# Attention sums with the edge weights stationary on TensorE, and the first casts of the adjacency matrix in pairs

## The chip, the core and the metric

The kernel runs on one core of a Trainium2 chip. The metric is the device time of one execution in microseconds (us), lower is better. TensorE is called PE here, VectorE DVE, ScalarE ACT, GpSimd POOL and SyncE SP, as the profile does.

## The reference

Four graph layers over 4096 nodes of 128 features, each added to its input and normalised by row. The change lies in the first one, an attention layer with two heads:

```python
conv = jnp.einsum('nd,hdf->hnf', x, kernels)                  # h = 2 heads, f = 64
a_self = jnp.einsum('hnf,hf->hn', conv, att_kernels[:, :F])
a_neigh = jnp.einsum('hnf,hf->hn', conv, att_kernels[:, F:])
scores = jax.nn.elu(a_self[:, :, None] + a_neigh[:, None, :], alpha=1.0)
mask = jnp.exp(adj * NEG_BIG) * NEG_BIG                       # an entry of adj that is 0 masks
p = jax.nn.softmax(scores + mask[None, :, :], axis=-1)
out = jnp.einsum('hnm,hmf->hnf', p, conv)
...
x = _layernorm(x + _L0_gnn_ref(...), axis=-1)                 # then layers L1, L2, L3
```

`x` is 4096x128 and `adj` 4096x4096, both float32; `adj` holds zeros and ones.

## The kernel before

**Units.** The 4096 target nodes are two blocks of 2048 (`BLOCKS`, `BW`). For one block and one head the sum over the 4096 source nodes goes in 32 tiles of 128. A tile of one head in one block is a *unit*, 128 in all (`UNITS`). A unit n holds a matrix of 128 source nodes by 2048 target nodes of unnormalised fp32 weights in `xring`, a ring of four. The units of a block are ordered as one half of the tiles with the first head, all tiles with the other head, and the other half with the first head. These stretches are the six *segments* of 16, 32, 16, 16, 32 and 16 units; `STARTS` and `STOPS` are their first units and ends.

**Work of a unit.** ACT computes exponentials into `ering` (L659, L662), DVE makes the raw weights (L908) and multiplies by the mask what PE has not masked (L918). For the first 1024 (even n) or 512 (odd n) of the 2048 columns the mask goes in through PE: ACT turns mask bits into `comp` (L629, for two units at a time), ACT seeds PSUM banks 0 to 3 (L646), and PE adds a matmul with a large diagonal (L452, fp8 in, two or one matmul of 512 columns). `mask(n + AHEAD)`, four units ahead, stands before `weigh(n)` in PE's program. The first `PLAIN` units have no part on PE; before unit `PLAIN`'s mask PE primes three banks (L446). ACT handles `comp` of units n + 2 and n + 3 before its exponentials of the even unit n.

**The product.** `weigh(n)` (L465) multiplies the unit by `convx`, 64 features of 128 source nodes and a column of ones: `convx` (128x65) is stationary and the weights stream past in four matmuls of 512 columns. Each fp32 matmul is two passes in the profile, each with its own weight load. The sums, 65 rows by 2048 targets, stay in PSUM banks 4 to 7 over a segment. At its end ACT copies them to `oT` (`sums`, L676, four copies); two units later PE transposes them back in four groups of four, one group before each of four units (`back`, L478, through bank 3), and ACT copies each group to `att` or `att_part` (`take`, L687), six to nine units behind the end. DVE's `finish` divides by the sum in the 65th column and adds to `xn`.

**What arrives.** The fp32 matrix `adj` is cast to fp8 in DRAM by 16 casts of POOL (`cast`, L373, two DMAs each, 512 columns of `adj` for one block). SP then loads each with a transposing DMA into `mring`, a ring of `MS` = 4 (L296); one load serves four tiles. Cast k for k = 1, 2, 3 waits for load k - 1; the later ones wait for a count of units (`CAST_AT`). So units 0 to 3 need load 0, units 4 to 7 load 1, and so on to 15.

**Ahead and behind.** A prologue on PE transposes `x` (L417), makes the features (L397) and four self terms (L406, `self_terms`, two in the midst of the prologue and two near its end). Behind the 128 units PE begins the second layer (`members`, L495), whose first products run between the last transposes; its later tiles wait for the first layer's normalised rows (`parts1_ready`).

Of the kernel before, what the change touches and what calls it, by code (L numbers as in the profile page):

```python
# [21 lines left out]
def build(nc, x, adj, att_w, att_v, w2, w3, w3_self, out):  # L22
# [29 lines left out]
    PW = max(PART)  # L52
    PLAIN = 6
    AHEAD = 4
# [9 lines left out]

    BACK_AT, TAKE_AT, FINISH_AT, SCALE_AT = 2, 6, 10, 9
    STATS_AT, NORMALISE_AT, LOW_AT = (15, 23), (25, 33), (30, 39)
# [12 lines left out]
    with ctx:  # L79
# [14 lines left out]
        comp = sb("comp", [P, CB, PW], int16)  # L94
        oT = sb("oT", [FX, BW])
        att = sb("att", [P, BT, FX])
# [109 lines left out]
        acc_copied = sem("acc_copied")  # L206
        back_made = sem("back_made")
        back_taken = sem("back_taken")
        added = sem("added")
# [71 lines left out]
        def _(sp):  # L281
# [6 lines left out]
            def load_mask(k):  # L288

                b, q = divmod(k, LOADS)  # L290
                sp.wait_ge(cast_done[k], 32)
                if k >= MS:
                    used = max(n for n in range(UNITS) if load_of(n) == k - MS) + 1
                    sp.wait_ge(p_made, used)
                    sp.wait_ge(comp_made, used // 2 - COMP_FIRST)
                sp.dma_start_transpose(mring[:, k % MS, :, :],  # L296
                                       adj_pairs[b * BW:(b + 1) * BW, q * P * LOAD:(q + 1) * P * LOAD]
                                       ).then_inc(mask_loaded[k % MS], 16)
# [66 lines left out]
        def _(pool):  # L365
# [9 lines left out]
            for k in range(BLOCKS * LOADS):  # L375
                if 1 <= k < MS:
                    pool.wait_ge(mask_loaded[k - 1], 16)
                if k >= MS:
                    pool.wait_ge(p_made, CAST_AT[k - MS])
                cast(k)  # L380
# [3 lines left out]
        def _(pe):  # L384
# [15 lines left out]

            def self_terms(half):

                pe.wait_ge(xT_copied, NG if half else 2)
                for q in range(2):
                    r = 2 * half + q
                    last = nc.tensor.matmul(ps[:, 6 * (1 - half) + q, :], v_wide,  # L406
                                            xT_all[:, r * GW:(r + 1) * GW], start=True, stop=True)
                last.then_inc(ea_summed, 1)

            for r in range(NG):  # L410
                if r == 3:
                    self_terms(0)
# [12 lines left out]
            self_terms(1)  # L425
            pe.wait_ge(diag_ready, 1)
            nc.tensor.matmul(ps[:, 3, P:P + 4], ones_f[0:4, :], m_diag[:], start=True, stop=True,
                             skip_group_check=True).then_inc(top4_ready, 1)

            pe.wait_ge(conv_copied, NG)  # L430
# [25 lines left out]
            def weigh(n):  # L456
# [5 lines left out]
                for r in range(ROUNDS):  # L462
                    if n and n in STARTS:
                        pe.wait_ge(acc_copied, ROUNDS * (STARTS.index(n) - 1) + r + 1)
                    last = nc.tensor.matmul(ps[0:FX, 4 + r, :], convx[:, u, h, :],  # L465
                                            xring[:, n % XB, r * GW:(r + 1) * GW],
                                            start=n in STARTS, stop=n + 1 in STOPS)
                    if n + 1 in STOPS and r < ROUNDS - 1:
                        last.then_inc(acc_done, 1)
                last.then_inc(pv_done, 1)  # L470

            def back(g, r, bank):

                pe.wait_ge(acc_copied, ROUNDS * g + r + 1)
                if bank == 3 and g + r:
                    pe.wait_ge(back_taken, ROUNDS * g + r)
                for i in range(GT):
                    last = nc.tensor.transpose(ps[:, bank, i * P:i * P + FX],  # L478
                                               oT[:, (r * GT + i) * P:(r * GT + i + 1) * P], ident_f[0:FX, 0:FX])
                last.then_inc(back_made, 1)  # L480

            for n in range(UNITS):
                if n + AHEAD < UNITS:
                    mask(n + AHEAD)
                for g in range(SEGMENTS - 1):
                    if 0 <= n - STOPS[g] - BACK_AT < ROUNDS:
                        back(g, n - STOPS[g] - BACK_AT, 3)
                weigh(n)
# [27 lines left out]
            pe.wait_ge(parts1_ready, 2)  # L516
            pe.wait_ge(back_taken, ROUNDS * (SEGMENTS - 1))
            for r in range(ROUNDS):
                members(0, 2 * r, 2 * r + 2)
                back(SEGMENTS - 1, r, 4 + r)  # L520
            members(0, 2 * ROUNDS, BT).then_inc(l1_begun, 1)
            pe.wait_ge(l1_loaded[1], 16)
            pe.wait_ge(back_taken, ROUNDS * SEGMENTS)
            pe.sem_inc(passed, 1)
# [89 lines left out]
        def _(act):  # L614
# [64 lines left out]
            def take(g, r, bank):  # L679


                b, k = divmod(g, len(WIDTHS))
                act.wait_ge(back_made, ROUNDS * g + r + 1)
                if r == 0 and g > 1:
                    act.wait_ge(added, FREED[g])
                into = att if k else att_part
                nc.scalar.activation(into[:, r * GT:(r + 1) * GT, :],  # L687
                                     ps[:, bank, :].rearrange("p (i c) -> p i c", c=P)[:, :, 0:FX],
                                     ACT.Copy).then_inc(back_taken, 1)

# [31 lines left out]
            for half in range(2):  # L722
                act.wait_ge(ea_summed, half + 1)
                bank = 6 * (1 - half)
# [7 lines left out]
            for n in range(UNITS):  # L732
# [4 lines left out]
                for g in range(SEGMENTS - 1):  # L737
                    if n == STOPS[g] + AHEAD - 1:
                        sums(g)
                    if 0 <= n - STOPS[g] - TAKE_AT < ROUNDS:  # L740
                        take(g, n - STOPS[g] - TAKE_AT, 3)
                for g in range(BT // LT):
# [3 lines left out]
            sums(SEGMENTS - 1)  # L746
            for r in range(ROUNDS):
                take(SEGMENTS - 1, r, 4 + r)
            for g in range(BT // LT, NT // LT):
# [68 lines left out]
        def _(dve):  # L818
# [150 lines left out]
            def finish(g, k, t0, t1, base):  # L969
# [213 lines left out]
```

## Time and profile before

| | us |
|---|---|
| median of 3 runs | 1001.5 (1000.11 to 1001.86) |
| profiled execution, its own time | 1002.31 |
| its span in the profile | 1000.3 |
| PE busy | 894.0 |
| DVE busy | 657.9 |
| ACT busy | 574.4 |
| product passes L465, 1024 | 468.6 |
| weight loads of L465, 1024 | 141.5 |
| return transposes L478, 96 | 10.1 |

The attention layer takes the first 584 us of the span. The durations that the profile gives for matmuls overlap: a pass's own duration includes the time until its results are out, so what a pass costs is read from the distance between starts.

### The profile page before, as it was taken

The numbers are of one execution on the slowest core, as the hardware profiler recorded it, in microseconds if no ns is written. First come the engines' busy times: TensorE is split into PE (matmuls) and PEld (weight loads), VectorE is DVE, ScalarE is ACT, GpSimd is POOL, SyncE is SP. The second block draws the span as 40 slices with busy tenths as digits, with TensorE's granted clock in tenths as the row PEclk, the third lists the DMA queues.
The fourth block names the chain that finished last, engine by engine and source line by source line (L and its number), as shares of the span: only waits on it lengthen the run. The fifth ranks groups of instructions, "written<-read, shape, count | busy, mean of one in ns | idle before, by whom it ended". The sixth has DMA issues, their size and how long they took to land.

```text
span 1000.3 us, 10746 instructions
## 1 busy us (share of the span) xinstructions
PE 894.0 (89%) x3792; PEld 421.1 (42%) x3792; DVE 657.9 (66%) x1054; ACT 574.4 (57%) x708; POOL 28.0 (3%) x36
## 2 busy tenths in 40 slices
PE   7446799999999998999999998999999999999950
PEld 5112233333333332333333367888555554555530
DVE  4836699999999999999999954545333232101038
ACT  2425799999999998999999632221213223010123
POOL 0000010010000100000000000000000000000000
PEclk9777899999999999999999999999999999999985
DMA  8879599989832997238000013566648474746302
GB/s 136 83 85 126 62 77 85 117 84 73 92 84 47 126 67 56 50 77 211 1 0 0 1 53 90 131 161 168 140 113 162 92 168 90 162 112 141 84 1 84
DMA packets 269643, 92.29 MB, mean 92 GB/s; under 512 B 198880, under 2 KB 269216, under 8 KB 269216
## 3 DMA queue, kind: packets, MB, share of 16 engines
q1 hardware_dynamic: 235904, 74.75, 33.9%
q0 software_dynamic: 33280, 16.78, 23.6%
q8 instruction: 26, 0.43, 0.2%
q10 hardware_dynamic: 416, 0.20, 0.1%
q14 instruction: 17, 0.14, 0.0%
HBM read 89.59 MB, written 18.91 MB: 108 GB/s over the span
## 4 chain that ended last, share of the span: by engine, by line
PE 69%; ACT 11%; DMA 10%; DVE 6%; issue 4%; POOL 0%; DVEq 0%; ACTq 0%; POOLq 0%
PE ps L465 30%; PE ps L552 22%; PE ps L495 10%; DMA adj<-in_adj 7%; ACT ering L662 4%; PE ps L452 3%; ACT ering L659 3%; DMA mring<-adj 3%; DVE xring L908 1%; PE ps L573 1%; PE ps L574 1%; ACT comp L629 1%; ACT xn L701 1%; ACT oT L676 1%; DVE xring L1144 1%
## 5 line engine op out<-in xcount | busy, mean ns | idle before, releaser
L465 PE MATMUL ps<-xring,convx 128*65 128x512 f32 x1024 | 468.6, 602 | 15.9 <-DVE xring L918 11.7
L908 DVE SCALAR_TENSOR_TENSOR xring<-ea_row,floor_r,ering 128x2048 f32<-128x2048 f32 x128 | 300.4, 2347 | 49.7 <-ACT ering L662 38.8
L465 PEld LDWEIGHTS ps<-xring,convx 128*65 128x65 f32 x1024 | 141.5, 140 | 282.5 <-issue 251.3
L918 DVE TENSOR_TENSOR xring<-xring,mring 128x1024 f32<-128x1024 f32 (+2 forms) x128 | 194.6, 1521 | 0.0
L662 ACT ACTIVATE ering<-ea_row,e_bias,sc 128x1024 f32<-128x1024 f32 (+2 forms) x128 | 188.5, 1474 | 0.8 <-DVE xring L908 0.7
L659 ACT ACTIVATE ering<-ps,e_bias,sc 128x1024 f32<-128x1024 f32 x122 | 120.0, 984 | 16.4 <-PE ps L452 9.9
L779 ACT ACTIVATE xring<-ps 128x512 f32<-128x512 f32 x16 | 9.6, 597 | 195.7 <-PE ps L552 195.7
L495 PE MATMUL ps<-parts_a,stream 128*128 128x257 f16 x1024 | 116.1, 276 | 4.7 <-DVE parts_a L963 4.7
L552 PE MATMUL ps<-stream,ea_row 128*128 128x512 fp8e4 x512 | 113.0, 380 | 0.0
L552 PE MATMUL ps<-stream,parts_a 128*128 128x512 fp8e4 x512 | 113.0, 380 | 0.0
L495 PEld LDWEIGHTS ps<-parts_a,stream 128*128 128x128 fp8e4 x1024 | 100.7, 99 | 19.6 <-issue 5.8
L646 ACT ACTIVATE ps<-ea_row 128x1024 f32<-128x1024 f32 x122 | 99.4, 814 | 4.2
L629 ACT ACTIVATE comp<-mring 128x1024 int16<-128x1024 int16 x61 | 63.7, 1044 | 44.1 <-DMA mring<-adj 44.1
L452 PE MATMUL ps<-comp,ident_big 128*128 128x512 fp8e4 x183 | 60.7, 387 | 25.5 <-ACT ps L646 25.5
L701 ACT ACTIVATE xn<-xn,shift_n,rstd 128x128 f32<-128x128 f32 (+1 forms) x96 | 39.6, 483 | 76.0 <-DVE shift_n L956 76.0
L1070 DVE TENSOR_SCALAR convx<-ps 128x512 f32 (+1 forms) x8 | 5.5, 692 | 110.5 <-PE ps L574 110.5
L552 PEld LDWEIGHTS ps<-stream,parts_a 128*128 128x128 f16 x512 | 50.2, 98 | 57.0
L552 PEld LDWEIGHTS ps<-stream,ea_row 128*128 128x128 f16 x512 | 50.1, 98 | 57.1
L963 DVE SCALAR_TENSOR_TENSOR parts_a<-xn,parts_a (+2 forms) x12 | 10.5, 872 | 72.7 <-ACT parts_a L708 72.7
L452 PEld LDWEIGHTS ps<-comp,ident_big 128*128 128x128 bf16 x183 | 17.6, 98 | 82.7 <-issue 79.9
L373 POOL DMA_DIRECT2D adj<-in_adj x32 | 27.8, 872 | 354.2 <-DVE xring L918 279.6
L573 PE MATMUL ps<-xring 128*128 128x128 f32 x128 | 25.0, 277 | 1.5 <-ACT xring L782 1.5
(121 smaller groups left out, 404.0 us busy)
## 6 DMA issues: line engine op xcount, KB each, us to landing
adj<-in_adj POOLq DMA_DIRECT2D x32, 512.0 KB, 17.3
stream<-adj SPq DMA_DIRECT2D x7, 2048.0 KB, 9.2
ea_row<-a_rows SPq DMA_DIRECT2D x3, 1024.0 KB, 5.3
xn<-in_x SPq DMA_DIRECT2D x4, 512.0 KB, 9.5
stream<-adj SPq DMA_DIRECT2D x2, 1024.0 KB, 5.6
out<-xn SPq DMA_DIRECT2D x8, 256.0 KB, 2.1
mring<-adj SPq DMA_TRANSPOSE x16, 6.0
stream<-adj SPq DMA_TRANSPOSE x16, 9.7
```

Source lines behind the costliest of these rows:

```text
L452: last = nc.tensor.matmul(ps[:, bank + i, :], ident_big[:], comp_j[:, (n // 2) % CB, cols, n % 2], start=False, stop=True, skip_group_chec ...
L465: last = nc.tensor.matmul(ps[0:FX, 4 + r, :], convx[:, u, h, :], xring[:, n % XB, r * GW:(r + 1) * GW], start=n in STARTS, stop=n + 1 in S ...
L495: last = nc.tensor.matmul(ps[:, 4 * slot + e, 0:2 * D + 1], stream[:, slot, t, first:first + 2 * P - 1:2], parts_a[:, t, :], start=t == 0, ...
L552: last = nc.tensor.matmul(ps[:, slot, :], parts[:, t, half * D:(half + 1) * D], stream_j[:, slot, t // 2, :, t % 2], start=t == 0 and half ...
L573: nc.tensor.matmul(ps[:, 4 + slot, cols], xT[:, slot, cols], w[:, 0, :], start=True, stop=False)
L629: nc.scalar.activation(comp[:, c % CB, :], mask_bits[:, load_of(n) % MS, unit(n)[2] // 2 % LOAD, 0:PW], ACT.Copy, scale=-1.0, bias=float(O ...
L646: nc.scalar.activation(ps[:, bank:bank + part // GW, :].rearrange("p b n -> p (b n)"), ea_row[:, unit(n)[1], 0:part], ACT.Copy).then_inc(s ...
L659: nc.scalar.activation(ering[:, n % EB, 0:part], ps[:, bank:bank + part // GW, :].rearrange("p b n -> p (b n)"), ACT.Exp, bias=e_bias[:, h ...
L662: nc.scalar.activation(ering[:, n % EB, part:BW], ea_row[:, h, part:BW], ACT.Exp, bias=e_bias[:, h, u:u + 1], scale=sc[:, h, u:u + 1]).the ...
L701: last = nc.scalar.activation(node, node, ACT.Identity, scale=rstd[:, at + i:at + i + 1], bias=shift_n[:, at + i:at + i + 1])
L908: nc.vector.scalar_tensor_tensor(out=xring[:, n % XB, :], in0=ea_row[:, h, :], scalar=floor_r[:, h, u:u + 1], in1=ering[:, n % EB, :], op0 ...
L918: nc.vector.tensor_tensor(rest, rest, mask_j[:, load_of(n) % MS, u // 2 % LOAD, part:BW, n % 2], ALU.mult).then_inc(p_made, 1)
```

## The change

Two things change. First, in `weigh` the 128x128 blocks of the unit's weights become the stationary operand and `convx` streams past with 65 columns: 16 matmuls a unit instead of 4. The sums then lie by row, 128 target nodes by 65, four tiles in a bank. `back`, `oT` and `take` go, and `sums` copies straight into `att` or `att_part`; `finish`, the next segment and the second layer wait for those copies. Second, cast 1 waits for the third load of `x` instead of mask load 0, loads 0 and 1 wait for cast 1, casts 2 and 3 both follow load 1, and loads 2 and 3 wait for cast 3. `PLAIN` grows from 6 to 8. The self terms are issued one by one near the end of the prologue, in banks 6, 7, 0 and 1.

```diff
-    PLAIN = 6
+    PLAIN = 8
...
-                sp.wait_ge(cast_done[k], 32)
+                sp.wait_ge(cast_done[k | 1 if k < MS else k], 32)
...
-                if 1 <= k < MS:
-                    pool.wait_ge(mask_loaded[k - 1], 16)
+                if k == 1:
+                    pool.wait_ge(x_loaded[2], 16)
+                if k == 2:
+                    pool.wait_ge(mask_loaded[1], 16)
...
-            def self_terms(half):
-
-                pe.wait_ge(xT_copied, NG if half else 2)
-                for q in range(2):
-                    r = 2 * half + q
-                    last = nc.tensor.matmul(ps[:, 6 * (1 - half) + q, :], v_wide,
-                                            xT_all[:, r * GW:(r + 1) * GW], start=True, stop=True)
-                last.then_inc(ea_summed, 1)
+            def self_terms(r):
+
+                nc.tensor.matmul(ps[:, (6, 7, 0, 1)[r], :], v_wide, xT_all[:, r * GW:(r + 1) * GW],
+                                 start=True, stop=True).then_inc(ea_summed, 1)
...
-                    last = nc.tensor.matmul(ps[0:FX, 4 + r, :], convx[:, u, h, :],
-                                            xring[:, n % XB, r * GW:(r + 1) * GW],
-                                            start=n in STARTS, stop=n + 1 in STOPS)
+                    for i in range(GT):
+                        first = (r * GT + i) * P
+                        last = nc.tensor.matmul(ps[:, 4 + r, i * FX:(i + 1) * FX],
+                                                xring[:, n % XB, first:first + P], convx[:, u, h, :],
+                                                start=n in STARTS and i == 0, stop=n + 1 in STOPS,
+                                                skip_group_check=True)
...
-            pe.wait_ge(back_taken, ROUNDS * (SEGMENTS - 1))
-            for r in range(ROUNDS):
-                members(0, 2 * r, 2 * r + 2)
-                back(SEGMENTS - 1, r, 4 + r)
-            members(0, 2 * ROUNDS, BT).then_inc(l1_begun, 1)
+            members(0, 0, BT).then_inc(l1_begun, 1)
             pe.wait_ge(l1_loaded[1], 16)
-            pe.wait_ge(back_taken, ROUNDS * SEGMENTS)
+            pe.wait_ge(acc_copied, ROUNDS * SEGMENTS)
...
-                if g:
-                    act.wait_ge(back_made, ROUNDS * g)
+                b, k = divmod(g, len(WIDTHS))
+                if g > 1:
+                    act.wait_ge(added, FREED[g])
+                into = att if k else att_part
...
-                    nc.scalar.activation(oT[:, r * GW:(r + 1) * GW], ps[0:FX, 4 + r, :], ACT.Copy
+                    nc.scalar.activation(into[:, r * GT:(r + 1) * GT, :],
+                                         ps[:, 4 + r, 0:GT * FX].rearrange("p (i c) -> p i c", c=FX), ACT.Copy
                                          ).then_inc(acc_copied, 1)
...
-                    dve.wait_ge(back_taken, ROUNDS * g + t1 // GT)
+                    dve.wait_ge(acc_copied, ROUNDS * g + t1 // GT)
```

PE's program at the first change of segment, before. L452 is the mask, L465 the product, L478 a return transpose; the first L465 rows shown belong to unit 16.

```order
97 L465 MATMUL ps<-xring,convx 65x512 [waits acc_copied,conv_scaled,p_made]
98 L465 MATMUL ps<-xring,convx 65x512 [waits acc_copied] x3
99 L452 MATMUL ps<-comp,ident_big 128x512 [waits seeded,comp_made]
100 L465 MATMUL ps<-xring,convx 65x512 [waits p_made]
101 L465 MATMUL ps<-xring,convx 65x512 x3
102 L452 MATMUL ps<-comp,ident_big 128x512 [waits seeded,comp_made]
103 L452 MATMUL ps<-comp,ident_big 128x512
104 L478 MATMUL ps<-ident_f,oT 128x65 [waits acc_copied]
105 L478 MATMUL ps<-ident_f,oT 128x65 x3
106 L465 MATMUL ps<-xring,convx 65x512 [waits p_made]
```

The same place after; L462 is now the product and L447 the mask.

```order
92 L462 MATMUL ps<-convx,xring 128x65 [waits acc_copied,conv_scaled,p_made]
93 L462 MATMUL ps<-convx,xring 128x65 x3
94 L462 MATMUL ps<-convx,xring 128x65 [waits acc_copied]
95 L462 MATMUL ps<-convx,xring 128x65 x3
96 L462 MATMUL ps<-convx,xring 128x65 [waits acc_copied]
97 L462 MATMUL ps<-convx,xring 128x65 x3
98 L462 MATMUL ps<-convx,xring 128x65 [waits acc_copied]
99 L462 MATMUL ps<-convx,xring 128x65 x3
100 L447 MATMUL ps<-comp,ident_big 128x512 [waits seeded,comp_made]
101 L462 MATMUL ps<-convx,xring 128x65 [waits p_made]
102 L462 MATMUL ps<-convx,xring 128x65 x15
103 L447 MATMUL ps<-comp,ident_big 128x512 [waits seeded,comp_made]
```

The transposes between mask and product are gone, and a unit is 16 short matmuls where it was 4 long ones.

SP's program at the start, before: each load waits for its own cast.

```order
2 L296 DMA_TRANSPOSE mring<-adj 128x2x2048 [waits cast_done0]
3 L296 DMA_TRANSPOSE mring<-adj 128x2x2048 [waits cast_done1]
4 L317 DMA a_rows<-stream 64x128 [waits eaT_ready]
5 L296 DMA_TRANSPOSE mring<-adj 128x2x2048 [waits cast_done2]
6 L304 DMA ea_row<-a_rows 128x2048 [waits a_saved]
7 L296 DMA_TRANSPOSE mring<-adj 128x2x2048 [waits cast_done3]
```

And after:

```order
2 L293 DMA_TRANSPOSE mring<-adj 128x2x2048 [waits cast_done1] x2
3 L314 DMA a_rows<-stream 64x128 [waits eaT_ready]
4 L293 DMA_TRANSPOSE mring<-adj 128x2x2048 [waits cast_done3]
5 L301 DMA ea_row<-a_rows 128x2048 [waits a_saved]
6 L293 DMA_TRANSPOSE mring<-adj 128x2x2048 [waits cast_done3]
```

Loads 0 and 1 now go together behind cast 1, loads 2 and 3 behind cast 3.

## Rows read from the trace of the kernel before

**Rows 1.** The page: PE's busy time, and granted clock in 40 slices, tenths.

```profile
PE 894.0 (89%) x3792; PEld 421.1 (42%) x3792; DVE 657.9 (66%) x1054; ACT 574.4 (57%) x708; POOL 28.0 (3%) x36
...
PEclk9777899999999999999999999999999999999985
```

**Rows 2.** Groups by form: line, engine, operation, shapes, count, busy us, mean ns.

```profile
L465 PE MATMUL ps<-xring,convx 128*65 128x512 f32 x1024 | 468.6, 602 | 15.9 <-DVE xring L918 11.7 <-ACT oT L676 4.2
```

**Rows 3.** Timeline of PE, a quiet stretch: start us, duration us, what, count.

```profile
205.27 3.60 PE L465 MATMUL ps<-xring,convx 128*65 128x512 f32 x8
208.71 0.38 PE L452 MATMUL ps<-comp,ident_big 128*128 128x512 fp8e4 x1
...
212.78 0.59 PE L465 MATMUL ps<-xring,convx 128*65 128x512 f32 x1
```

**Rows 4.** Timelines of DVE and of ACT behind a change of segment.

```profile
143.52 2.34 DVE L908 SCALAR_TENSOR_TENSOR xring<-ea_row,floor_r,ering 128x2048 f32<-128x2048 f32 x1
...
150.85 2.34 DVE L908 SCALAR_TENSOR_TENSOR xring<-ea_row,floor_r,ering 128x2048 f32<-128x2048 f32 x1
...
141.47 2.02 ACT L676 ACTIVATE oT<-ps 65x512 f32<-65x512 f32 x4
...
144.33 1.21 ACT L659 ACTIVATE ering<-ps,e_bias,sc 128x1024 f32<-128x1024 f32 x1
...
151.49 1.19 ACT L659 ACTIVATE ering<-ps,e_bias,sc 128x1024 f32<-128x1024 f32 x1
```

**Rows 5.** Timeline of PE, first change of segment (units 15 to 19).

```profile
137.49 3.60 PE L465 MATMUL ps<-xring,convx 128*65 128x512 f32 x8
...
142.19 3.62 PE L465 MATMUL ps<-xring,convx 128*65 128x512 f32 x8 [0.67 <-ACT oT L676]
...
149.73 0.41 PE L478 MATMUL ps<-ident_f,oT 65*128 65x65 f32 x4
149.98 3.60 PE L465 MATMUL ps<-xring,convx 128*65 128x512 f32 x8
...
155.32 0.44 PE L478 MATMUL ps<-ident_f,oT 65*128 65x65 f32 x4 [1.53 <-ACT att_part L687]
```

**Rows 6.** Timeline of PE in a later layer, products with 128x128 fp32 blocks stationary.

```profile
722.50 0.39 PE L573 MATMUL ps<-xring 128*128 128x128 f32 x2
...
724.06 0.39 PE L574 MATMUL ps<-xring 128*128 128x128 f32 x2
```

**Rows 7.** The chain that ended last, its start: start us, duration us, what.

```profile
2.24 20.93 DMA adj<-in_adj
...
23.19 7.43 DMA mring<-adj
...
31.77 17.89 DMA adj<-in_adj
...
74.24 5.82 DMA mring<-adj
```

**Rows 8.** Windows: us, engines' busy us (count), PEclk, DMA share, GB/s.

```profile
30.91:49.68 18.77, 9.05 (x16) 2.61 (x16) 16.52 (x9) 8.51 (x5) 1.73 (x2) 0.64 0.84 56
...
140.00:148.00 8.00, 7.33 (x19) 2.28 (x18) 8.00 (x5) 7.94 (x11) 1.69 (x2) 1.00 1.18 86
```

**Rows 9.** Timeline of PE at the start: units 4 and 9.

```profile
85.37 5.26 PE L465 MATMUL ps<-xring,convx 128*65 128x512 f32 x8
...
114.95 3.60 PE L465 MATMUL ps<-xring,convx 128*65 128x512 f32 x8
```

**Rows 10.** Timeline of PE and DVE at the end of the attention layer.

```profile
583.84 1.05 PE L495 MATMUL ps<-parts_a,stream 128*128 128x257 f16 x8
...
586.72 0.70 DVE L976 TENSOR_TENSOR att<-att,att_part 128x520 f32<-128x520 f32 x1 [8.82 <-ACT att L687]
...
600.23 7.25 PE L495 MATMUL ps<-parts_a,stream 128*128 128x257 f16 x64 [1.07 <-DVE parts_a L963]
...
611.07 11.15 PE L495 MATMUL ps<-parts_a,stream 128*128 128x257 f16 x85 [3.59 <-DVE parts_a L963]
```

More of the change, by code:

```diff
@@ L63, in build @@
     NORM = 6 + 3 * NEWTON
-    BACK_AT, TAKE_AT, FINISH_AT, SCALE_AT = 2, 6, 10, 9
+    FINISH_AT, SCALE_AT = 10, 9
     STATS_AT, NORMALISE_AT, LOW_AT = (15, 23), (25, 33), (30, 39)
@@ L94, in build @@
         comp = sb("comp", [P, CB, PW], int16)
-        oT = sb("oT", [FX, BW])
         att = sb("att", [P, BT, FX])
@@ L206, in build @@
         acc_copied = sem("acc_copied")
-        back_made = sem("back_made")
-        back_taken = sem("back_taken")
         added = sem("added")
@@ L399, in features @@
                 last.then_inc(conv_made, 1)
-            def self_terms(half):
-                pe.wait_ge(xT_copied, NG if half else 2)
-                for q in range(2):
-                    r = 2 * half + q
-                    last = nc.tensor.matmul(ps[:, 6 * (1 - half) + q, :], v_wide,
-                                            xT_all[:, r * GW:(r + 1) * GW], start=True, stop=True)
-                last.then_inc(ea_summed, 1)
+            def self_terms(r):
+                nc.tensor.matmul(ps[:, (6, 7, 0, 1)[r], :], v_wide, xT_all[:, r * GW:(r + 1) * GW],
+                                 start=True, stop=True).then_inc(ea_summed, 1)
             for r in range(NG):
-                if r == 3:
-                    self_terms(0)
                 pe.wait_ge(x_loaded[r // 2], 16)
@@ L424, in _ @@
             nc.tensor.transpose(ps[0:4, 3, 0:P], m4[:], ident_f[:]).then_inc(m4_turned, 1)
-            self_terms(1)
+            self_terms(0)
             pe.wait_ge(diag_ready, 1)
@@ L428, in _ @@
                              skip_group_check=True).then_inc(top4_ready, 1)
+            for r in range(1, ROUNDS):
+                self_terms(r)
             pe.wait_ge(conv_copied, NG)
@@ L470, in weigh @@
                 last.then_inc(pv_done, 1)
[L472 to L480, printed above, removed]
             for n in range(UNITS):
@@ L484, in _ @@
                     mask(n + AHEAD)
-                for g in range(SEGMENTS - 1):
-                    if 0 <= n - STOPS[g] - BACK_AT < ROUNDS:
-                        back(g, n - STOPS[g] - BACK_AT, 3)
                 weigh(n)
@@ L675, in sums @@
                         act.wait_ge(pv_done, STOPS[g])
-                    nc.scalar.activation(oT[:, r * GW:(r + 1) * GW], ps[0:FX, 4 + r, :], ACT.Copy
+                    nc.scalar.activation(into[:, r * GT:(r + 1) * GT, :],
+                                         ps[:, 4 + r, 0:GT * FX].rearrange("p (i c) -> p i c", c=FX), ACT.Copy
                                          ).then_inc(acc_copied, 1)
[L679 to L689, printed above, removed]
             def normalise(chain, steps, normed, nth, high, parts, t0, tiles, piece=None, at=0):
@@ L722, in _ @@
             for half in range(2):
-                act.wait_ge(ea_summed, half + 1)
+                act.wait_ge(ea_summed, 2 * half + 2)
                 bank = 6 * (1 - half)
@@ L739, in _ @@
                         sums(g)
-                    if 0 <= n - STOPS[g] - TAKE_AT < ROUNDS:
-                        take(g, n - STOPS[g] - TAKE_AT, 3)
                 for g in range(BT // LT):
@@ L746, in _ @@
             sums(SEGMENTS - 1)
-            for r in range(ROUNDS):
-                take(SEGMENTS - 1, r, 4 + r)
             for g in range(BT // LT, NT // LT):
```

## The prediction, made before the changed kernel was run

> **What bounds the kernel now.** I read the page first, then the groups by form, then the timelines. The page [rows 1] shows TensorE (PE) busy for 894.0 of 1000.3 us; the groups [rows 2] show that 1024 passes of the attention product (L465) make 468.6 us of that. The PE timeline in a quiet stretch [rows 3] gives the beat: a unit's 8 passes take 3.44 us (205.27 to 208.71), so 0.430 us a pass of 512 columns; one mask matmul adds 0.21 us and two add 0.43. A pair of units takes 212.78 - 205.27 = 7.51 us with no idle time. VectorE (DVE) needs 150.85 - 143.52 = 7.33 us for a pair when it never waits, ScalarE (ACT) 151.49 - 144.33 = 7.16 us [rows 4]. So PE sets the pace, with 0.2 and 0.35 us of slack behind it. Three engines almost level: a dearer product shows in full, a cheaper one would give 0.2 us a pair before DVE took over.
>
> From unit 9 (114.95) to the first L495 behind the last unit (583.84) [rows 9, 10] are 468.9 us. Its 119 units of 3.44 us are 409.4, its 171 mask matmuls of 0.2155 us 36.8; 22.7 us are neither. Most of it sits at the five changes of segment: 20 groups of return transposes and the waits around them.
>
> **The product, turned round.** Before: 4 matmuls a unit, each in two passes of 512 columns, stationary 128x65. After: 16 matmuls, 32 passes of 65 columns, stationary 128x128 of fp32. Streamed columns alone would cost 65/512 x 0.430 = 0.055 us a pass, 1.75 us a unit, half of now. But each pass needs its weights loaded. The nearest rows are the fp32 products L573 and L574 [rows 6]: stationary 128x128, 16 passes; 722.50 to 724.06 are 14 passes, 0.1114 us each. Their stream of 128 columns is 0.1075 us by the same rate, so the pass is at or just above what its load takes, and I take the load as the limit: 0.1114. Bounds: below, 0.107, if what is over the stream is no part of the load; above, 0.118, as the transposes L478 with 65 columns, four from 149.73 to 149.98 and so 0.0625 each [rows 5], stand 0.007 over their stream and a doubled fixed part may come on top. Ordinary value: 32 x 0.1114 = 3.565 us a unit against 3.44, so +0.125. A mask matmul behind a unit starts when the last short stream is over (0.057) and covers the load of the next unit's first block, which gives back 0.054 a masked unit. Sum over 119 units, 114 of them masked: 14.9 - 6.2 = **+8.7 us**. With 0.107 it is -7.6, with 0.118 +33. The pair then takes 7.65 us: further above DVE's 7.33 and ACT's 7.16, so their slack is 0.3 and 0.5.
>
> What the rows say on hiding: in L573 and L574 load and stream of 128 columns each go in 0.1114 together, so they run beside one another. The Trainium skill's page "TensorE: Matmul & The Clock Gate", Part 3, The mechanism, says a weight load overlaps a running matmul only when it is for other rows of the array, and its section LDWEIGHTS puts 128 columns at 128/1.2 = 107 ns; a full block would then wait for the stream. Rows 6 disagree with the first and agree with the second; the sum by the first is the second rival below.
>
> **The return transposes go.** 20 groups of L478 run inside the loop, 0.25 us each (149.73 to 149.98): **-5.0 us**, all on PE's path. The last four run among L495 and are counted below.
>
> **The change of segment.** Before, unit 16 starts 142.19 - 137.49 = 4.70 us behind unit 15 where 3.87 is usual: 0.83 us for the first copy of four on ACT (L676, four in 2.02 us). At 155.32 PE sits 1.53 us until ACT has taken the transposed sums out of bank 3 [rows 5]. Together 2.36 us of waits. After, nothing goes through bank 3; the one wait left is for the first copy, now 260 columns instead of 512, and ACT gives 4 copies of about 0.3 (L687's shape, 0.39 with its tail) for 4 of 0.48 and 4 of 0.27. ACT still arrives there late by some 0.4 us, so I leave 0.4 to 0.9 a change. That gains 1.5 to 2.0 here. Less the transposes the loop has 22.7 - 5.0 = 17.7 us beyond its work, 3.5 a change, so others carry more than these two waits, and a longer beat of PE lets DVE and ACT catch up on a part of it. I take 1.9 us each, five times: **-9.5 us**, between -5 and -13. The covers: DVE then has weights ready 2 to 4 us ahead of PE by its 7.33 beat, which holds as long as a pair on PE costs over 7.33. What then stays, some 8 us, is normalisation that DVE and ACT do between units.
>
> **The start.** The chain [rows 7] alternates cast, load, cast, load: 20.93, 7.43, 17.89 and so on to a load of 5.82, with 1.1 us between a load's end and the next cast. A cast by itself moves its 1.05 MB written in 18.77 us, 56 GB/s; where two overlap the window of 140 to 148 shows 86 GB/s, hence 12.2 us a cast [rows 8]. So a second cast right behind a first costs 12.2 instead of 17.9, 30 us a pair (24 if both go at that rate, 36 if nothing overlaps). After: cast 1 ends at 23.2 + 12.2 = 35.4; load 0 lands at 42.8, load 1 some 4.8 later at 47.6; casts 2 and 3 are issued 1.1 later and end at 78.7; load 2 lands at 84.6, load 3 at about 92, with the ea_row broadcast between them on SP's queue. What waits: the mask of unit 8 stands ahead of unit 4 on PE and on ACT ahead of unit 6, in both kernels, so units 4 on need load 2. Before, it landed at 80.06 and unit 4 began at 85.37; unit 8 had to wait for load 3 in the same way, one cast and one load later, and unit 9 began at 114.95 [rows 7, 9]. After, unit 4 begins at 84.6 + 5.3 = 89.9, takes 5.5 with a low clock at its start, and units 5 to 8 follow at 3.83: unit 9 at 110.7. Gain **-4.3 us**; 24 us a pair makes it -10, 36 makes it +2. Units 6 and 7 without a mask on PE cost DVE 1.1 and 0.6 us more, hidden while PE catches up. The self terms moved to the end of the prologue, and x's last load slowed by cast 1, have as their cover the 12 us by which load 0 lands later than before.
>
> **The end.** Before, DVE starts the last sums at 586.72, 2.88 us after PE's last product, behind copy, transpose and copy [rows 10]. After, the copy of r = 1 needs only half of the last unit: it is done some 1.2 us before the last product ends. That is 4.1 sooner. PE's own work up to there is 1.0 us less, so the wait of 1.07 us at 600.23 goes, and the second one (3.59 us, to 611.07) ends 4.1 us sooner: **-4.1 us**. The 85 matmuls from 611.07 begin at the low clock and lose about 1.5 us; with a shorter idle time they may not: -0.8.
>
> **Sum** against the profiled execution's 1002.3 us: +8.7 - 5.0 - 9.5 - 4.3 - 4.1 - 0.8 = -15.0, so 987.3; the median of the runs stands 0.8 below that execution, so **986 us**.
>
> **Rivals.** (1) Slower: the pass costs more than 0.1155 us. 3.7 thousand passes of the loop are bound by their load, so 15 us of gain are gone at 4.1 ns more a pass. For it: twice the fixed part of L478 would do; no row has 128 fp32 columns loaded behind a stream of 65. Against: rows 6 hold 0.1114 over 14 passes. At 0.119 it gives 1014. (2) The load isn't hidden by a short stream: 0.1114 + 0.055 a pass, 3.7 thousand times 0.055: +203, 1189 us. Rows 6 speak against it. (3) The clock stays at the lower level. PEclk on the page is 7 tenths in the second to fourth slice, where PE idles between loads, and 9 in the loop [rows 1]: there the clock changes between 1.2 and 2.4 GHz. The 8 passes from 85.37, the first ones at the low level, last 5.26 us where 3.60 is usual [rows 9]. In the new stream columns move for only about half of the time, and no row shows a long stream like that after an idle stretch. If it stayed at 1.2 GHz a pass would be 0.223 us and a pair 15.3 us: 3.85 more a unit, 119 units, some 1450 us. The same page of the Trainium skill, Part 4, says transposes do not count as PE busy in the same way, so what counts there is not plain occupation; no run here shows which way this stream falls. (4) Casts in a pair do not overlap and only the other terms come: 992 to 1000; the change then doesn't do at the start what its words say.
>
> **Chances.** As worked out, 0.60 (972 to 996); (4) 0.09, still faster; near no change 0.04; (1) 0.11; (3) 0.12; (2) 0.04. A measurement of this kernel can tell about 0.2% from no change. Faster: 0.60 + 0.09 = 0.69; same 0.04; slower 0.27. The range runs from 970 (0.107 a pass) to 1015 (most of rival 1), and leaves (2), (3) and the ends out.
>
> **What would show it.** Right: passes of the product 0.111 apart; a pair at 7.65; no idle time four units behind a change of segment; unit 9 near 111; the last wait of L495 ending some 4 us nearer to the last product, 23 us behind it; granted clock 1.0 from 115 on. Wrong: passes 0.116 or more apart, or 0.055 with DVE at its 7.33 beat (then about 965); a clock of 0.5 beyond the first units; the second cast of a pair landing 18 us behind the first.

## The result, and the profile after

The changed kernel takes 1410.01 us, median of 4 runs (1407.38 to 1410.45), against 1001.68 us before (1000.11 to 1003.12): 1.407 times the time, with a 95% interval of 1.4044 to 1.4099. The prediction was 986 us, between 970 and 1015, so it is wrong by 424 us. The profiled execution took 1409.87 us, its span is 1407.9.

Read the clock first. The granted clock is the share of 2.4 GHz at which TensorE runs: 1.00 is 2.4 GHz, 0.50 is 1.2 GHz. From the page of the profile of the kernel after, the line of busy times and the granted clock in 40 slices (answering to [rows 1]):

```profile
PE 1332.8 (95%) x6765; PEld 1165.6 (83%) x6765; DVE 666.8 (47%) x1054; ACT 566.7 (40%) x679; POOL 27.9 (2%) x36
...
PEclk9555555555555555555555555555799999999995
```

Before, the clock's line held 7 in slices 2 to 4 and 9 in nearly all others. Now it holds 5 in 27 slices in a row: TensorE runs at 1.2 GHz from 31 us to the end of the attention layer. PE is busy 95% of the span and still at the low clock. In windows over the two stretches of the kernel after (start and end us, length, then busy us and count of PE, PEld, DVE, ACT, POOL, then the granted clock, DMA share and GB/s):

```profile
31.00:1000.00 969.00, 941.86 (x4290) 911.71 (x4291) 510.03 (x348) 467.85 (x470) 24.18 (x28) 0.50 0.33 41
1000.00:1375.00 375.00, 370.72 (x2367) 237.60 (x2364) 114.33 (x508) 74.68 (x155) 0.00 (x0) 1.00 0.55 124
```

The clock is 0.50 for 969 us and goes to 1.00 at 1000.2, just behind the start of the dense matmuls of L480:

```profile
996.79 1.06 PE L462 MATMUL ps<-convx,xring 128*128 128x65 f32 x4
997.65 3.52 PE L480 MATMUL ps<-parts_a,stream 128*128 128x257 f16 x19
```

The PE timeline after shows the beat, where [rows 3] showed it before:

```profile
117.44 6.92 PE L462 MATMUL ps<-convx,xring 128*128 128x65 f32 x32
124.16 0.63 PE L447 MATMUL ps<-comp,ident_big 128*128 128x512 fp8e4 x1
124.58 6.92 PE L462 MATMUL ps<-convx,xring 128*128 128x65 f32 x32
131.30 1.06 PE L447 MATMUL ps<-comp,ident_big 128*128 128x512 fp8e4 x2
132.16 1.17 PE L462 MATMUL ps<-convx,xring 128*128 128x65 f32 x5
```

A pair of units takes 132.16 - 117.44 = 14.72 us, where it was 7.51. The 32 passes of a unit take 6.72 us (117.44 to 124.16). No row shows an idle time of PE ahead of it. Of the last 160 passes, which have no masks between them, the chain that ended last has one piece:

```profile
963.83 34.03 PE ps L462 x160
```

That is 0.213 us a pass. The groups of the kernel after (as [rows 2]) say who waits now:

```profile
L462 PE MATMUL ps<-convx,xring 128*128 128x65 f32 x4096 | 885.8, 415 | 16.3 <-DVE xring L886 16.3
L876 DVE SCALAR_TENSOR_TENSOR xring<-ea_row,floor_r,ering 128x2048 f32<-128x2048 f32 x128 | 300.9, 2351 | 434.3 <-PE ps L462 397.2
L640 ACT ACTIVATE ering<-ps,e_bias,sc 128x1024 f32<-128x1024 f32 x120 | 118.8, 990 | 411.1 <-PE ps L447 411.1
```

In these two lines DVE waits 397 us and ACT 411 us for PE. The work of both is about as long as before (666.8 and 566.7 us busy, where it was 657.9 and 574.4); the loss is PE's.

Where the 407.6 us of span came from, by three marks. Unit 9 starts at 124.58, where [rows 9] had 114.95: +9.6. From there to the first matmul behind the last unit are 997.65 - 124.58 = 873.1 us where it was 468.9: +404.2. The rest takes 1407.9 - 997.65 = 410.3 where it was 416.5: -6.2. So the loop holds the loss, and the start and the end do not.

### The profile page after: what moved, and what is told of

Its sections match the earlier page's. It is cut to its first block, busy times and chain, and to the rows that moved or that the text cites. A ratio compares the mean times of both kernels' runs of the same rounds, so it can differ in the third digit from the quotient of the medians.

```text
span 1407.9 us, 16633 instructions
## 1 busy us (share of the span) xinstructions
PE 1332.8 (95%) x6765; PEld 1165.6 (83%) x6765; DVE 666.8 (47%) x1054; ACT 566.7 (40%) x679; POOL 27.9 (2%) x36
## 4 chain that ended last, share of the span: by engine, by line
PE 91%; DMA 5%; DVE 2%; ACT 1%; SPq 0%; POOL 0%; issue 0%; DVEq 0%
PE ps L462 59%; PE ps L533 16%; PE ps L480 8%; PE ps L447 5%; DMA adj<-in_adj 3%; PE ps L554 1%; PE ps L555 1%; DMA mring<-adj 1%; DMA xn<-in_x 1%; DVE xring L1112 0%; PE ps L543 0%; DVE xn L1083 0%; ACT ering L772 0%; SPq L293 0%; POOL adj L370 0%; DVE xring L1119 0%
## 5 line engine op out<-in xcount | busy, mean ns | idle before, releaser
L462 PEld LDWEIGHTS ps<-convx,xring 128*128 128x128 f32 x4096 | 901.7, 334 | 44.6 <-issue 16.8
L462 PE MATMUL ps<-convx,xring 128*128 128x65 f32 x4096 | 885.8, 415 | 16.3 <-DVE xring L886 16.3
L886 DVE TENSOR_TENSOR xring<-xring,mring 128x1536 f32<-128x1536 f32 (+2 forms) x128 | 196.2, 1533 | 5.5 <-DMA mring<-adj 5.5
L643 ACT ACTIVATE ering<-ea_row,e_bias,sc 128x1536 f32<-128x1536 f32 (+2 forms) x128 | 189.8, 1483 | 11.1 <-DVE xring L876 11.0
L480 PE MATMUL ps<-parts_a,stream 128*128 128x257 f16 x1024 | 114.8, 276 | 0.0
L480 PEld LDWEIGHTS ps<-parts_a,stream 128*128 128x128 fp8e4 x1024 | 100.9, 99 | 13.9
L447 PE MATMUL ps<-comp,ident_big 128*128 128x512 fp8e4 x180 | 101.3, 631 | 1.4 <-ACT ps L627 1.4
L447 PEld LDWEIGHTS ps<-comp,ident_big 128*128 128x128 bf16 x180 | 36.6, 217 | 2.3 <-ACT ps L627 2.3
```

The costliest lines, as they stand in the source:

```text
L447: last = nc.tensor.matmul(ps[:, bank + i, :], ident_big[:], comp_j[:, (n // 2) % CB, cols, n % 2], start=False, stop=True, skip_group_chec ...
L462: last = nc.tensor.matmul(ps[:, 4 + r, i * FX:(i + 1) * FX], xring[:, n % XB, first:first + P], convx[:, u, h, :], start=n in STARTS and i ...
L480: last = nc.tensor.matmul(ps[:, 4 * slot + e, 0:2 * D + 1], stream[:, slot, t, first:first + 2 * P - 1:2], parts_a[:, t, :], start=t == 0, ...
L643: nc.scalar.activation(ering[:, n % EB, part:BW], ea_row[:, h, part:BW], ACT.Exp, bias=e_bias[:, h, u:u + 1], scale=sc[:, h, u:u + 1]).the ...
L886: nc.vector.tensor_tensor(rest, rest, mask_j[:, load_of(n) % MS, u // 2 % LOAD, part:BW, n % 2], ALU.mult).then_inc(p_made, 1)
```

## The experiments

Two questions stood open: which part of the change takes the clock down, and what in that part does. The theory going in: the stream of short products does not bring the clock up, whatever goes before it. The rivals: the new start's idle time does it (so that a push would mend it for good), or the new product is slow by itself.

**1. The start alone.** The old product with the new casts, loads, self terms and `PLAIN` 8; of the edit, the waits of the first casts and loads:

```
-                sp.wait_ge(cast_done[k], 32)
+                sp.wait_ge(cast_done[k | 1 if k < MS else k], 32)
...
-                if 1 <= k < MS:
-                    pool.wait_ge(mask_loaded[k - 1], 16)
+                if k == 1:
+                    pool.wait_ge(x_loaded[2], 16)
+                if k == 2:
+                    pool.wait_ge(mask_loaded[1], 16)
...
```

> The kernel before with the new start alone: casts 0 and 1 in a pair, casts 2 and 3 in a pair, PLAIN 8, self terms late; its product of 512 streamed columns is kept. My sum gives the start -4.3 us, bounds -10 and +2: about 997 us. If the second cast of a pair still takes 18 us the result is 1000 or more. The granted clock of the loop stays at 1.0.

Measured: 995.03 us against 1001.62, ratio 0.9936 (0.992 to 0.9952). The start is a gain of 6.6 us by itself, and the clock in the loop is at its upper level. The chain that ended last, of this run:

```profile
14.72 20.00 DMA adj<-in_adj
...
47.99 28.35 DMA adj<-in_adj
```

The second pair of casts takes 28.35 us. Unit 9 starts at 108.35, where it was 114.95.

**2. The product alone.** The new product with the old casts and loads and `PLAIN` 6; the self terms stay late. Of the edit, one line:

```
-                sp.wait_ge(cast_done[k | 1 if k < MS else k], 32)
+                sp.wait_ge(cast_done[k], 32)
...
```

> The changed kernel with the old start (each cast behind the load before it, PLAIN 6). Theory S, that the loss is the product's sparse stream at the lower clock: the clock stays at 0.5 from the first product on, passes 0.213 us apart, total 1410 give or take 10. Rival, that the new start is to blame (it moves the dense self terms away and leaves PE cold at the first unit): the clock rises as in the kernel before and the total is near 990.

Measured in one execution: 1406.05 us, granted clock 0.5 from 31 us on for 966 us. The product keeps the clock down, with the old start as with the new. A window in the middle of the loop:

```profile
100.00:385.00 285.00, 285.00 (x1299) 276.01 (x1299) 146.00 (x79) 143.71 (x141) 13.86 (x16) 0.50 0.48 45
```

**3. A push ahead of unit 4.** 18 dense matmuls of 512 columns where 3 prime the banks (the same values are written again):

```
-                    for i in range(3):
+                    for i in [0, 1, 2] * 6:
```

> The changed kernel with the three dense 512-column priming matmuls of unit 8's mask written six times over, so 18 in a row at about 0.43 us (7.7 us at the lower clock) just before unit 4. Theory R, the stream is only too sparse to raise the clock and holds it once it is up: clock 1.0 from about 95 us on, passes 0.111 apart, total about 990. Theory S, the stream is too sparse to hold it too: the clock is up for a few us and falls back, total about 1410.

Measured: four executions of 1396.95, 1397.25, 1341.78 and 1150.33 us, median 1369.37. The traced one is the first; its windows:

```profile
92.00:111.00 19.00, 19.00 (x167) 18.53 (x165) 17.12 (x9) 18.87 (x19) 0.00 (x0) 1.00 0.00 1
114.00:300.00 186.00, 186.00 (x848) 180.01 (x848) 99.26 (x54) 95.84 (x95) 7.39 (x9) 0.50 0.51 51
```

The push brings the clock up, and for five units it stays there, with 65 columns a pass. PE's timeline shows both levels, and the place between them:

```profile
103.53 0.38 PE L447 MATMUL ps<-comp,ident_big 128*128 128x512 fp8e4 x1
103.74 3.68 PE L462 MATMUL ps<-convx,xring 128*128 128x65 f32 x32
107.26 0.59 PE L447 MATMUL ps<-comp,ident_big 128*128 128x512 fp8e4 x2
107.69 3.68 PE L462 MATMUL ps<-convx,xring 128*128 128x65 f32 x32
111.21 0.38 PE L447 MATMUL ps<-comp,ident_big 128*128 128x512 fp8e4 x1
112.51 6.48 PE L462 MATMUL ps<-convx,xring 128*128 128x65 f32 x32 [0.92 <-DVE xring L886]
```

At 2.4 GHz the 32 passes take 111.21 - 107.69 = 3.52 us up to the mask that follows. Then PE waits 0.92 us for DVE, which had the scaling of the second head's columns (L859, 2.32 us) to do ahead of unit 9's weights, and the clock, which was at 1.00 up to 113.2 us, is down from there to the end of the loop. The first window has 167 matmuls in 19 us with PE never idle; so the new product is not slow by itself.

**4. The same again.**

> The kicked kernel once more, for a second trace. Its four executions were 1150 to 1397 us apart. If the thin stream only just fails to hold the high level, the clock is up at unit 4 again and falls at another place, with no idle time of PE ahead of the fall; total anywhere between 1000 and 1400. If something in the program takes it down, it falls at 113 us again and the total is 1395.

Measured: 1397.02 us. The clock is at 1.00 from 89.8 to 113.7 and falls at the same place:

```profile
112.69 6.23 PE L462 MATMUL ps<-convx,xring 128*128 128x65 f32 x32 [0.92 <-DVE xring L886]
```

**5. A longer push,** 36 matmuls, which delays PE and was meant to let DVE come first at unit 9:

```
-                    for i in range(3):
+                    for i in [0, 1, 2] * 12:
```

> The kicked kernel with 36 dense matmuls instead of 18, so that unit 4 begins some 4 us later and DVE is ahead at unit 9. In both traces of the kicked kernel the clock fell at 113 us, right behind a wait of PE of 0.92 us for DVE before unit 9. Theory I, a short wait of PE in the thin stream takes the clock down: now it holds until the next wait, at units 79 to 80 (normalisation on DVE), and stays down from there: 4 + 990 + 48 units x 3.67 = about 1170. Theory D, the thin stream loses the level by itself after some time: it falls within some tens of us again, 1340 to 1400.

Measured: 1156.98 (the traced one), 1402.37, 1353.25 and 1400.56 us. That DVE would be ahead was a miss: PE waits the same 0.92 us at unit 9. In the traced execution the clock lives through that wait and stays up to 393.1 us. The two places on PE, and the windows on both sides of the second:

```profile
116.96 3.79 PE L462 MATMUL ps<-convx,xring 128*128 128x65 f32 x32 [0.92 <-DVE xring L886]
...
391.21 0.59 PE L447 MATMUL ps<-comp,ident_big 128*128 128x512 fp8e4 x2
393.78 7.06 PE L462 MATMUL ps<-convx,xring 128*128 128x65 f32 x32 [1.97 <-ACT att_part L659]
```

```profile
90.00:385.00 295.00, 292.18 (x2521) 282.03 (x2519) 283.07 (x160) 273.76 (x276) 20.74 (x24) 1.00 0.83 77
410.00:600.00 190.00, 190.00 (x867) 183.91 (x867) 101.62 (x89) 101.89 (x109) 0.00 (x0) 0.50 0.17 40
```

The clock goes down within a wait of 1.97 us for ACT, at the change of segment at unit 80. So with 65 columns a pass the clock can stay up for 300 us once it is up. All three falls stand in or just behind a short wait, but the wait of 0.92 us had a fall behind it in two traces and none in the third, so the wait alone does not decide it. After the fall PE runs on without idle time and the clock does not come back for 355 us, until the dense matmuls. Of the theory going in, that whatever goes before would not matter, this part is refuted: a push does bring the clock up. It doesn't mend the kernel; it makes its time a matter of where the clock falls.

The traced execution is near the 1170 us of theory I, and the other three are near the 1340 to 1400 of theory D. The executions of the two pushed kernels come in the same three groups: 1397 and 1401, 1342 and 1353, 1150 and 1157 us. An estimate: a unit costs (14.72 - 7.68) / 2 = 3.5 us more at the low clock, so the middle group would have lost the clock some 14 to 16 units behind unit 9, and the fast one some 70 behind it, near unit 80. No trace shows the middle group.

**6. More columns a pass.** Load and stream are what the change altered in the product, so the stream is now varied with the load left alone. Each pass streams 128 columns of the two heads' values, of which 65 are wanted and 63 are thrown away. The weight load is the same; the sums stand 128 apart in the bank. Both heads are scaled in the prologue, as each pass reads columns of both.

```
-                        last = nc.tensor.matmul(ps[:, 4 + r, i * FX:(i + 1) * FX],
-                                                xring[:, n % XB, first:first + P], convx[:, u, h, :],
+                        last = nc.tensor.matmul(ps[:, 4 + r, i * P:i * P + WIDE],
+                                                xring[:, n % XB, first:first + P],
+                                                convx[:, u, :, :].rearrange("p h f -> p (h f)")[:, 2 * h:2 * h + WIDE],
...
```

> The changed kernel with 128 streamed columns a pass instead of 65 (the 63 others are the neighbouring head's and are thrown away), both heads scaled in the prologue. If only the share of time in which columns move matters, the stream is dense: the clock rises within the first units, passes 0.111 apart as in rows 6, total 985 to 995. If it is the weight load of 128 fp32 columns in every pass that keeps the clock down, the clock stays at 0.5 and the total is about 1410.

Measured: 988.01 us (987.13 to 989.29), ratio 0.9867 (0.9849 to 0.9885). Nearly twice the columns, and 422 us less than after. A pass takes 0.1116 us (3.57 for the 32 of a unit without masks), a pair of units 7.79.

**7. The control:** the same kernel with 65 columns, to tell the columns from the other edits (spacing of the sums, scaling in the prologue). The slices of `convx` and of the sums are written for any width from here on.

```
-    WIDE = 128
+    WIDE = 65
...
```

> Control of the run with 128 streamed columns: the same kernel in all else (sums spaced 128 columns apart in the bank, both heads scaled in the prologue), but 65 streamed columns a pass, as in the changed kernel. Theory S, the streamed columns make the difference: the clock stays at 0.5, total about 1405. Rival, the earlier scaling or the spacing did it: total about 985.

Measured in one execution: 1408.79 us, clock 0.5 from 33 to 999 us. The same window of the run with 128 columns and of this one:

```profile
100.00:385.00 285.00, 285.00 (x2453) 277.81 (x2453) 276.18 (x170) 265.67 (x267) 20.79 (x24) 1.00 0.80 81
...
100.00:385.00 285.00, 285.00 (x1298) 275.74 (x1298) 146.11 (x78) 142.69 (x140) 13.82 (x16) 0.50 0.46 42
```

The columns alone make the difference.

**8. 96, 112 and 80 columns.** Fewer for nothing, if the clock still comes up:

> 96 streamed columns a pass. Load-bound still (0.110 a pass, as the kicked run showed at the high level), columns moving for three quarters of the time. If the clock rises: a pair of units costs 7.68 instead of 7.79 us, so 6 us less than with 128: about 982. If it does not rise or falls back in the stream: 1100 to 1410.

> 112 streamed columns a pass, 0.094 us of stream within a load of 0.110. If the clock rises: 7.70 us a pair, about 983. If not: 1100 to 1410.

> 80 streamed columns a pass. The stream is denser than with 65 (at which the clock stayed down) and thinner than with 96 (at which it rose). If it rises and holds: the same pace as with 96, bound by the load, about 985. If it does not rise: about 1405. If it rises and falls back at some point, as in the kicked kernel: in between, and executions far apart.

Measured: 96 columns 985.7 us (984.06 to 985.89), ratio 0.9839 (0.9816 to 0.9862); 112 columns 985.65 (985.26 to 986.41), ratio 0.9845 (0.9824 to 0.9867); 80 columns 1412.21 (1411.04 to 1412.92), ratio 1.4102 (1.4075 to 1.413). Windows of the run with 80 and of the run with 96 columns, in the middle of the loop:

```profile
100.00:385.00 285.00, 285.00 (x1293) 275.99 (x1293) 145.95 (x78) 141.96 (x140) 13.86 (x16) 0.50 0.46 42
```

```profile
100.00:380.00 280.00, 279.92 (x2424) 273.46 (x2423) 273.29 (x168) 263.95 (x265) 20.75 (x24) 1.00 0.84 82
```

In both PE is all but never idle and its weight loads are busy for 97 and 98% of the time. They differ by 16 columns a pass, and the clock is 0.50 in one and 1.00 in the other. With 96 columns the clock comes up in the first four units already, at 49 us, and falls while PE waits 21 us for load 2. Unit 4 starts at the low clock again, and by unit 5 the clock is up:

```profile
87.05 5.30 PE L463 MATMUL ps<-convx,xring 128*128 128x96 f32 x32
92.18 0.38 PE L448 MATMUL ps<-comp,ident_big 128*128 128x512 fp8e4 x1
92.40 3.71 PE L463 MATMUL ps<-convx,xring 128*128 128x96 f32 x32
```

The clock falls at a short wait in other streams too; what they have, and the stream of 65 columns did not show in any run, is the way back. At unit 80 PE waits some 2 us in each of these kernels. The unit and the next one with 128 columns, and unit 80 of the kernel before:

```profile
387.55 5.44 PE L463 MATMUL ps<-convx,xring 128*128 128x128 f32 x32 [1.91 <-ACT att_part L662]
...
393.04 3.73 PE L463 MATMUL ps<-convx,xring 128*128 128x128 f32 x32
```

```profile
395.72 5.32 PE L465 MATMUL ps<-xring,convx 128*65 128x512 f32 x8 [2.31 <-ACT oT L676]
```

In both, and with 112 columns (a wait of 1.93 us, then 5.43 us for the unit), the clock falls and is up again within the unit. With 96 columns, and with 128 and the old start (experiment 9), waits of 1.94 and 1.91 us there have no fall behind them.

**9. 128 columns with the old start.** Does the start bring as much on the new product?

> 128 streamed columns with the old start (each cast behind the load before, PLAIN 6). The start alone was worth -6.6 us on the old product (995.0 against 1001.6). If the two parts add up: 988.0 + 6.6 = 994.6. If the high clock of the new product hangs on the new start: above 1100.

Measured: 990.47 us (990.31 to 991.4), ratio 0.9894 (0.9873 to 0.9916). Unit 9 starts at 112.45, and at 108.72 with the new start; of these 3.7 us 2.5 are left in the time (3.4 when each run is compared with the runs of the kernel before beside it). On the old product the start was worth 6.6. The two are not the sum of their parts. The traces show where the difference sits: with the old start the fourth mask load lands at 101.6 us in this run, and at 104.7 in the kernel before, as each of the four casts ahead of it is 0.2 to 1.0 us shorter. Why they are is open. The scaling of the second head, which stands in the prologue in both runs with 128 columns, is not it: in the kernel before unit 9 has no wait for DVE, and in the start alone it has one of 1.25 us, which makes the gain of 6.6 smaller and not larger.

The kernels with 96 and 112 columns are 15.0 and 15.1 us below the kernel before, 1.5% and clear of the noise, and 424 us below the changed one.

## Why the prediction was wrong, point by point

**The step that failed** is the first term, "The product, turned round": "Ordinary value: 32 x 0.1114 = 3.565 us a unit". It takes a duration from [rows 6], read at 2.4 GHz, and carries it into a stream in which the clock is a question of its own. The sum has no term for the clock in the loop. The bounds of 0.107 and 0.118 then enclose only errors of the upper level. The pass in the kernel after took 0.213 us. The text saw the mechanism in its third rival, said that columns would move for about half of the time and that no row shows such a stream behind an idle stretch, and still gave it 0.12. The unknown was the largest price in the prediction, 4 tenths of the kernel's time, with no row for or against it; that is the place for far more than 0.12, and for a range that says so.

**The price of the third rival** was 1450 us and the time is 1410. It doubled 0.1114 to 0.223 a pass, where 0.213 was measured, and had the pair at 15.3 us where it takes 14.72. That is 0.29 us a unit too much, 35 of the 40 us over 119 units.

**What is right once the clock is up.** The run with 96 columns carries out the rest of the sum. Its PE timeline in a quiet stretch:

```profile
200.70 3.71 PE L463 MATMUL ps<-convx,xring 128*128 128x96 f32 x32
204.25 0.59 PE L448 MATMUL ps<-comp,ident_big 128*128 128x512 fp8e4 x2
204.68 3.71 PE L463 MATMUL ps<-convx,xring 128*128 128x96 f32 x32
208.22 0.38 PE L448 MATMUL ps<-comp,ident_big 128*128 128x512 fp8e4 x1
208.44 3.71 PE L463 MATMUL ps<-convx,xring 128*128 128x96 f32 x32
```

- The pass at 2.4 GHz: predicted 0.1114 us. Measured 0.1116 with 96 and with 128 columns (3.57 us for the 32 passes of a unit that has no mask behind it, near the end of the loop). It does not depend on what streams: the load sets it, as the step said. The second rival (load not hidden, 0.055 more a pass) is refuted.
- What a mask matmul gives back by covering a load, predicted at 0.054 us: with 65 columns the passes take 3.52 us up to the mask (experiment 3), against 32 x 0.1116 = 3.57: 0.05. With 96 it is 3.57 - 3.55 = 0.02, with 128 nothing. So the 65 columns at 2.4 GHz would cost about what was predicted: a pair takes 111.21 - 103.53 = 7.68 us there, predicted 7.65.
- The product term with 96 columns: a pair takes 208.44 - 200.70 = 7.74 us, of which 0.65 are masks; so 3.545 a unit with a mask and 3.57 without, 114 and 5 of them: 422.0, and 422.0 - 409.4 = +12.6 where +8.7 was predicted. Of these 3.9 the 31 columns more make some 3, by the smaller give-back.
- The return transposes: gone, -5.0 by [rows 5], as predicted.
- The changes of segment: the loop from unit 9 to its end takes 570.76 - 107.87 = 462.9 us; products and masks are 422.0 + 36.8 of it, so 4.1 us are neither, where before it was 22.7, or 17.7 without transposes: -13.6, predicted -9.5. Some 1.7 us of this is the low clock in unit 80 of the kernel before (5.32 us for 3.62), which did not come in this trace and did with 112 and 128 columns. The wait for the first copy, for which 0.4 to 0.9 us was left, is not there at four of the changes seen (at units 16, 48, 64 and 112 no idle time); only at unit 80 PE waits:

```profile
385.05 3.78 PE L463 MATMUL ps<-convx,xring 128*128 128x96 f32 x32 [1.94 <-ACT att_part L662]
```

- The loop in sum: 462.9 against 468.9, -6.0; predicted -5.8. Two errors of 4 us of opposite sign cancel, so the sum looks better than its terms.
- The start: predicted -4.3, and a pair of casts at 30 us. The pair took 27.3 us in the kernel after and 28.35 in the start alone; unit 9 is at 107.87, -7.1. The size was off, within the bounds given. One part of it is not the change's: unit 9 waits 1.25 us for DVE in the start alone and 0.92 in experiment 3, and not here, where the second head is scaled in the prologue.
- The end: the last sums on DVE start at 569.59 (L949), 1.17 us ahead of the end of the last product, where [rows 10] had them 2.88 behind. That is 4.05 us sooner, predicted 4.1. The first wait of the dense matmuls is gone, and the second begins them again at 594.24, 23.5 us behind the last product, predicted 23:

```profile
570.76 21.42 PE L482 MATMUL ps<-parts_a,stream 128*128 128x257 f16 x192
594.24 8.02 PE L482 MATMUL ps<-parts_a,stream 128*128 128x257 f16 x56 [2.06 <-DVE parts_a L936]
```

  From the last product on it is 412.84 us, where it was 416.46: -3.6, predicted -4.9 with the clock's 0.8. Those 0.8 did not come: behind the last wait it is 983.6 - 594.24 = 389.4 us, and before 1000.3 - 611.07 = 389.2.
- In sum -7.1 - 6.0 - 3.6 = -16.7 us of span, where -15.0 was predicted: 983.6 of span and 985.7 us of time. That this kernel, with 31 columns more a pass, lands on the predicted 986 is in part luck, as misses of 1 to 4 us of both signs cancel. What the sum lacked, a hundred times as large, is the clock.

In the kernel after, the start gained nothing that could be seen at unit 9, since units 4 to 8 had already gone at the low clock: unit 4 began at 87.99, some 2 us sooner than the 89.9 predicted, unit 9 at 124.58.

## What to carry to other kernels

A matmul's duration holds at the clock at which it was read. Where a change makes TensorE load more and stream less, ask of the clock first, before any term is added up: a stream may keep the engine busy all the time and still not bring the clock up, and the price is a factor of two on all of it. Look in the trace for a long stretch with the new ratio of columns to loads, and where there is none, measure that alone before the rest is built. Look also behind an idle stretch: a stream that holds the clock may not be able to bring it back. Only the columns were varied here, with fp32 loads of 128 columns; whether their number or their ratio to the load decides is not shown. If the load bounds the pass anyway, moving columns that are thrown away cost almost nothing (a pair of units takes 7.68 us with 65 of them, 7.74 with 96, 7.79 with 128, all at 2.4 GHz), and here they brought back 424 us.

## What the runs showed that was not expected

- TensorE stayed at 1.2 GHz for 966 to 969 us in the runs with 65 columns (without a push) and with 80 for each load of 128 fp32 columns, and in some 910 of them PE had no idle time; in the loops of those with 96, 112 and 128 it was at 2.4 GHz, but for single units. The Trainium skill's page "TensorE: Matmul & The Clock Gate", Part 1, What's actually happening, says the gate goes by how busy PE has been recently. The rows of experiment 8 show that the profile's busy share of PE does not tell which clock a stream gets: it is 100% in both, and the edit between them is the columns a pass.
- The clock that a stream gets depends on what came before it: after a push the same 65 columns ran at 2.4 GHz, for 24 us in two traces and for 304 us in a third. It fell at waits of 0.92, 0.92 and 1.97 us, and stayed up at another of 0.92. In the kernel before and with 112 and 128 columns it fell at waits of 2.31, 1.93 and 1.91 us too, but came back within the unit; with 65 columns it did not come back before the dense matmuls. Why one of these waits takes it down and another doesn't stays open.
- A pass bound by its load of 128 fp32 columns follows the granted clock: 0.1116 us at 2.4 GHz, 0.213 at 1.2. The Trainium skill's page "TensorE: Matmul & The Clock Gate", in LDWEIGHTS, puts a load of 128 columns at 128/1.2 = 107 ns; the rows at the upper level agree within 5 ns, those at the lower do not. By a sentence in Part 3, The mechanism, of the same page of the Trainium skill, a load overlaps a running matmul only for other rows of the array. That does not hold in these rows: with 96 and with 128 columns a pass takes the same 0.1116 us, so load and stream run side by side. The same section also names loads into the background weight buffer as pulled ahead of running matmuls, and with that the rows agree.
- The second pair of casts, issued back to back, takes 26.8 to 28.4 us in the runs with the new start; one such cast by itself takes 16.7 to 17.9 us in those with the old (17.89 in [rows 7]). They overlap more than the estimate of 30 us had it.
